# Four single PSUM banks handed out by the timetable, keys masked straight out of PSUM, and a new order of work in a fused attention and transformer kernel

## The chip, the cores and the metric

The kernel is one program on one core of a Trainium2 chip. The core has a matrix engine (TensorE, PE in the profile), a vector engine (VectorE, DVE), a scalar engine (ScalarE, ACT), a general engine (GpSimd, POOL) and a queue that issues DMAs (SyncE, SP). The metric is the device time of one execution, in microseconds (us), lower is better. Before the change the median of three runs is 1179.61 us (1179.2 to 1179.79).

## The reference, cut to what matters

The input is 16 sequences of 256 tokens with 128 features, in float32. All is computed from the layer-normed input `xn`, and three things are added.

```python
xn = _layernorm(x)
x + _L0_attn_ref(xn, ...) + _L0_ffn_ref(xn, ...)

# branch A: 16 heads of size 8, causal, over 256 tokens; rx is xn with rotary positions
q, k, v = rx @ Wq.T, rx @ Wk.T, xn @ Wv.T
out = softmax(causal(q @ k.T) / sqrt(8)) @ v @ Wo.T + bo

# branch B: two layers, 8 heads of size 64, windows of 64 tokens (each sees its own and the last)
h = shift_token(x); q, k, v = split(h @ wqkv)
q, k = l2norm(q) * qs, l2norm(k) * ks, rotated and scaled by position
x = x + softmax(q @ k.T) @ v @ wo
h = layernorm(shift_token(x)) * lg + lb; a, g = split(h @ w1 + b1)
x = x + (a * gelu(g)) @ w2 + b2
```

## The kernel before, in words

The batch is worked in eight turns of two sequences (512 tokens, four tiles of 128). There is no loop on the chip: the program is written out, and the order in which each engine meets its steps comes from a timetable. `TIMES` (lines 84 to 156) gives each step a time inside its turn, `PERIOD` (line 83) is the distance from one turn's times to the next one's, and `steps_of` (line 171) sorts every engine's steps by turn times `PERIOD` plus the step's time. So steps of neighbouring turns interleave. The numbers are used for nothing but the order: an engine runs its list in order, and waits at each step for semaphores.

The steps that this text names, with the lines of the kernel before (a step is named with its index, as `scores.12`; in the step `scores` the indices 0 to 11 are branch A, 12 to 15 the first layer of branch B, 16 to 19 the second):

- PE: `turn_x` and `turn_rx` transpose the normed and the rotated input (896, 902). `qk_a` makes branch A's queries and keys in one double bank (908). `v_a` makes its values (914). `proj_qk` and `proj_v` are branch B's projections of a tile (921, 927), `turn_k` and `turn_q` transpose keys and queries (934), `scores` adds the mask and multiplies (955 to 983), `turn_lo` and `turn_hi` transpose the probabilities (995), `values` multiplies by the values (1023 to 1036), `proj_a` and `wo` are the output projections (1044, 1051), and `centre`, `var`, `spread`, `up`, `down`, `final` are the second half of a layer (1057 to 1089).
- DVE: `mask_k` writes eight copies of branch A's keys, each with all but one head's rows set to zero (735, eight instructions per sequence, from the copy `KA` in SBUF). `sines` and `sums` are part of the rotary step and the norm (749, 755), `maxima` the negated row maxima of the scores (770), `evac_hi` and `evac_k` copies out of PSUM (778, 762), `newton_h` refines an inverse root (821 to 827), `hid` multiplies the two halves of the hidden layer (841).
- ACT: `exps` are the exponentials (597, 600), `evac_lo`, `evac_q`, `evac_v`, `evac_rx` and `evac_qk_a` copies out of PSUM (607, 581, 565, 540, 545 and 546), `copy_qk` and `square` (552, 558), `guess` and `guess_h` first guesses of inverse roots, `gelu` (630).
- POOL: `rotate` (457 to 462), `residual` adds a bias to the input kept for the end (466), `cosines`, `add_sines`, `scale` and the small `clamp` and `newton` work on a tile of queries and keys (474 to 499), `normalise` divides probabilities by their sums (505).

PSUM's eight banks of 512 columns are six places: two doubles (1024 columns), handed out in turn to `scores`, `proj_qk`, `qk_a` and `up`; two that are handed out in turn to all transposes, `proj_a`, `var` and `spread`; one (`single`) for `v_a`, `proj_v`, `wo`, `centre`, `down`, `final`; and one (`out`) for `values`. Each place has two semaphores, `filled` and `emptied`; `take` waits until the place's last user has been emptied, `full` waits for a fill, `taken` for an emptying (lines 358 to 372). The probabilities have three places in SBUF (`PROB`).

Twice the program does something for all turns at once. Before the very first `scores` PE folds a bias through 24 small matmuls (878), and before the first `maxima` DVE folds weights (`folded_weights`, 674 and 676).

## Time and profile before

| | |
|---|---|
| median of 3 runs | 1179.61 us |
| the profiled execution's own time | 1182.7 us |
| its span, first to last instruction | 1180.8 us |
| mean granted TensorE clock | 0.979 of full speed |
| VectorE busy | 838.5 us, 71% |
| ScalarE busy | 818.4 us, 69% |
| GpSimd busy | 660.3 us, 56% |

The profile was taken from one execution, whose time is 1182.7 us, 3.1 us above the median of the timed runs. "Busy" is the time in which an engine had an instruction in it. For PE a busy share near the whole says that matmuls follow each other; they overlap, so that four matmuls of 0.6 us each may take 1.9 us together. "Idle before" is time in which the engine had nothing in it, with the instruction whose end let it go on. The weight loads have a row of their own (PEld) and belong to the same queue as PE.

### The profile page before, as it was taken

Reading aid. Unit: us, or ns where it says so; the run is one execution under the profiler, and the core shown is the slowest. Engines: PE = TensorE matmul, PEld = TensorE weight load, DVE = VectorE, ACT = ScalarE, POOL = GpSimd, SP = SyncE. Lnnn points to the kernel's source line nnn. Section 1 sums busy time; section 2 is a strip of 40 time slices with the busy share of each in tenths; the row PEclk is TensorE's granted clock in tenths of the full one; section 3 lists DMA queues with packets and bytes.
Section 4 is the critical chain, followed back from the end, with each engine's and each line's share of the span. In section 5 each row is a group of like instructions: output and inputs, shape, how many; then the busy total and the mean of one; then the engine's idle time right before and its main releaser. Section 6 shows DMA issues by size and latency. Waiting matters only on the chain. (4 is left out here: it accounts for less than half of the span.)

```text
span 1180.8 us, 32366 instructions
## 1 busy us (share of the span) xinstructions
PE 1067.4 (90%) x12508; PEld 682.2 (58%) x12508; DVE 838.5 (71%) x1328; ACT 818.4 (69%) x2370; POOL 660.3 (56%) x651
## 2 busy tenths in 40 slices
PE   4699998999989999899989999899998999999986
PEld 1375664756646565565646556475664656566563
DVE  4766768677686677867678676876769677785662
ACT  3475876768676787766868577776867678686671
POOL 4831886229761497416874178722976149750570
PEclk9799998999999999999999999999999999999998
DMA  5000000000000000000000000000000000000000
GB/s 177 1 2 1 2 1 1 21 1 3 1 1 20 1 3 1 2 19 2 2 1 21 1 2 2 1 21 1 2 1 2 20 1 3 1 2 11 2 3 9
DMA packets 14946, 10.97 MB, mean 9 GB/s; under 512 B 3490, under 2 KB 14028, under 8 KB 14796
## 3 DMA queue, kind: packets, MB, share of 16 engines
q1 hardware_dynamic: 10572, 6.80, 2.0%
q10 hardware_dynamic: 4224, 2.10, 0.6%
q8 instruction: 103, 1.69, 0.6%
q14 instruction: 47, 0.39, 0.1%
HBM read 6.79 MB, written 2.10 MB: 8 GB/s over the span
## 5 line engine op out<-in xcount | busy, mean ns | idle before, releaser
L474 POOL TENSOR_TENSOR AN<-AN,COS_B 128x1024 f32<-128x1024 f32 x64 | 151.2, 2362 | 113.1 <-ACT SQ L558 113.1
L770 DVE TENSOR_REDUCE NMAX<-ps_double 128x8 f32<-128x1024 f32 (+1 forms) x160 | 193.5, 1218 | 29.2 <-PE ps_double L983 12.0
L995 PE MATMUL ps_turned<-CONST,PROB 128*128 128x128 f32 x1280 | 188.6, 279 | 10.9 <-POOL PROB L505 5.0
L600 ACT ACTIVATE PROB<-ps_double,NMAX 128x256 f32<-128x256 f32 (+1 forms) x512 | 168.2, 451 | 40.0 <-DVE NMAX L770 27.2
L505 POOL TENSOR_TENSOR PROB<-PROB,RSUM 128x1024 f32<-128x1024 f32 x64 | 121.1, 1902 | 119.1 <-DVE RSUM L782 119.1
L995 PEld LDWEIGHTS ps_turned<-CONST,PROB 128*128 128x128 f32 x1280 | 141.7, 141 | 75.6 <-issue 59.9
L597 ACT ACTIVATE PROB<-ps_double,NMAX 128x128 f32<-128x128 f32 x512 | 180.8, 401 | 5.2 <-DVE NMAX L770 4.3
L480 POOL TENSOR_TENSOR AN<-AN,T 128x1024 f32<-128x1024 f32 x64 | 151.6, 2369 | 0.0
L921 PE MATMUL ps_double<-WQKV,H 128*128 128x512 f32 x256 | 126.7, 619 | 12.2 <-ACT PROB L600 10.4
L607 ACT ACTIVATE PT<-ps_turned 128x512 f32<-128x512 f32 x160 | 98.3, 615 | 53.8 <-PE ps_turned L995 53.8
L552 ACT ACTIVATE AN<-ps_double 128x1024 f32<-128x1024 f32 x64 | 65.7, 1026 | 87.2 <-PE ps_double L921 87.2
L778 DVE COPY PT<-ps_turned 128x512 f32<-128x512 f32 x160 | 109.7, 685 | 22.4 <-PE ps_turned L995 21.9
L499 POOL TENSOR_TENSOR AN<-AN,NN 128x1024 f32<-128x1024 f32 x64 | 123.2, 1925 | 1.9
L597 ACT ACTIVATION_READ_ACCUMULATOR PROB<-ps_double,NMAX 128x1 f32 x512 | 123.3, 241 | 0.0
L1076 PE MATMUL ps_double<-HC,W 128*128 128x512 f32 (+1 forms) x192 | 97.5, 642 | 24.0 <-DVE HIDT L841 22.6
L457 POOL TENSOR_TENSOR RX<-XN,CONST 128x256 f32<-128x256 f32 x16 | 11.6, 724 | 175.8 <-DVE XN L718 175.8
L749 DVE TENSOR_TENSOR T<-ps_double,SIN_B 128x512 f32<-128x512 f32 x128 | 82.0, 682 | 29.2 <-issue 20.7
L965 PE MATMUL ps_double<-KMA,QA 64*64 64x256 f32 (+1 forms) x1536 | 100.4, 342 | 0.0
L735 DVE TENSOR_SCALAR KMA<-KA,CONST 128x256 f32<-128x256 f32 x128 | 93.4, 799 | 0.0
L934 PEld LDWEIGHTS ps_turned<-CONST,AN 128*128 128x128 f32 x512 | 58.8, 143 | 59.3 <-issue 29.7
L934 PE MATMUL ps_turned<-CONST,AN 128*128 128x128 f32 x512 | 74.9, 282 | 17.8 <-ACT QB L581 9.0
L755 DVE TENSOR_REDUCE NN<-SQ 128x16 f32<-128x1024 f32 x64 | 77.6, 1212 | 17.6 <-ACT SQ L558 17.5
(126 smaller groups left out, 2013.2 us busy)
## 6 DMA issues: line engine op xcount, KB each, us to landing
X<-in_L_attn_input SPq DMA_DIRECT2D x8, 256.0 KB, 3.1
out<-OUT ACTq DMA_DIRECT2D x8, 256.0 KB, 2.5
WQKV<-in_L_ffn_wqkv SPq DMA_DIRECT2D x2, 768.0 KB, 5.7
W<-in_L_ffn_w SPq DMA_DIRECT2D x2, 341.0 KB
KMA<-in_constants SPq DMA_DIRECT2D x1, 640.0 KB, 5.7
WO<-in_L_ffn_wo SPq DMA_DIRECT2D x2, 256.0 KB
CONST<-in_constants SPq DMA_DIRECT2D x1, 420.0 KB, 3.3
W<-in_L_ffn_w SPq DMA_DIRECT2D x4, 64.0 KB
```

What stands on the lines that cost most here:

```text
L474: pool.tensor_tensor(an, an, COS_B[:, layer, t % 2, :, None, :].to_broadcast([P, 2, HB, DB]), ALU.mult).then_inc(cosines_ready, 1)
L480: pool.tensor_tensor(an, an, T2[:, tile_slot(i, k) % 2, :], ALU.add).then_inc(rotated, 1)
L499: pool.tensor_tensor(an, an, NN[:, tile_slot(i, k) % 4, 6, :, None].to_broadcast([P, 2 * HB, DB]), ALU.mult).then_inc(qk_ready, 1)
L505: pool.tensor_tensor(p, p, RSUM[:, r, 0:2 * heads, None].to_broadcast([P, 2 * heads, 1024 // (2 * heads)]), ALU.mult).then_inc(shares_read ...
L597: ins = act.activation(p, b[:, c], ACT.Exp, bias=NMAX[:, r % 3, one], accum_out=SUM[:, r % 3, one])
L600: ins = act.activation(p, b[:, c], ACT.Exp, bias=NMAX[:, r % 3, one])
L770: dve.tensor_reduce(NMAX[:, double_slot(i, k) % 3, 0:2 * heads], b[:, :].rearrange("p (h k) -> p h k", h=2 * heads), AX_X, ALU.max, negate ...
L778: dve.tensor_copy(PT[:, double_slot(i, k) % 2, 1, :], b[:, :]).then_inc(empties("turn_hi", i, k), 1)
L921: ins = pe.matmul(b[:, n * INNER:(n + 1) * INNER], h, WQKV[:, k // TILES, n * INNER:(n + 1) * INNER], start=True, stop=True)
L934: ins = pe.transpose(b[:, c * P:(c + 1) * P], AN[:, tile_slot(i, k) % 3, n:n + P], IDENT)
L965: ins = pe.matmul(banks[half][out_rows, two, block], QA[rows, i % 2, t * P + 64 * q:t * P + 64 * q + 64], KMA[rows, h0 + two.start:h0 + tw ...
L995: ins = pe.transpose(b[:, n * P:(n + 1) * P], p[:, n * P:(n + 1) * P], IDENT)
```

## The change

Five things are changed together.

1. The places `turned0`, `turned1`, `single` and `out` become four equal places `single0` to `single3`. Which of them a step gets is fixed when the program is written: of the four (or of the two doubles) the one whose last user is emptied earliest by the timetable (`emptied_at`). `values` leaves its place's `filled` count alone, so a second count is kept.
2. Branch A's `qk_a` becomes two steps, `q_a` and `k_a`, each with a single place. ACT copies the queries out (`evac_qa`). The copy `KA` is gone: DVE masks the keys straight out of PSUM, in four `mask_k` steps of two instructions for both sequences at once (eight instructions of 512 elements in place of sixteen of 256).
3. `PROB`, `NMAX`, `SUM` and `RSUM` have four places in place of three.
4. The folding of bias and weights moves from the first `scores` and `maxima` to the first `var` and `newton_h`, and three waits on it go.
5. The timetable is new. `PERIOD` is 15482 (15795 before), and almost every step's time is another.

```diff
-PERIOD = 15795
+PERIOD = 15482
 TIMES = {
...
-    "residual": (6555,),
+    "residual": (17766,),
...
-DOUBLES, TURNED = ("scores", "proj_qk", "qk_a", "up"), ("turn_x", "turn_rx", "turn_k", "turn_q", "turn_lo", "turn_hi", "proj_a",
-                                                         "var", "spread")
-SINGLES = ("v_a", "proj_v", "wo", "centre", "down", "final")
+DOUBLE_BANKS, SINGLE_BANKS = ("double0", "double1"), ("single0", "single1", "single2", "single3")
+BANKS = DOUBLE_BANKS + SINGLE_BANKS
+DOUBLES = ("scores", "proj_qk", "up")
...
+def emptied_at(name, k):
+
+    if name == "values":
+        return TIMES["evac_ob"][k - A_DOUBLES] if k >= A_DOUBLES else TIMES["evac_oa"][k // 2]
+    return max(TIMES[by][3 if by == "mask_k" else k] for by in EMPTIED_BY[name])
...
+            bank = min(DOUBLE_BANKS if name in DOUBLES else SINGLE_BANKS, key=lambda n: free_from[n])
+            free_from[bank] = i * PERIOD + emptied_at(name, k)
             count[bank] += 1
-            self.turn[key] = (bank, count[bank])
+            fills[bank] += name != "values"
+            self.turn[key] = (bank, count[bank], fills[bank])
...
-        PROB = sb("PROB", [P, 3, 2, 512])
+        PROB = sb("PROB", [P, 4, 2, 512])
...
-                    act.activation(QA[:, i % 2, :], b[:, 0:N], ACT.Copy)
-                    act.activation(KA[:, :], b[:, N:2 * N], ACT.Copy).then_inc(empties("qk_a", i), 1)
+                elif name == "evac_qa":
+                    b = full(act, "q_a", i)
+                    if i >= 2:
+                        full(act, "scores", i - 2, A_DOUBLES - 1)
+                    act.activation(QA[:, i % 2, :], b[:, :], ACT.Copy).then_inc(empties("q_a", i), 1)
...
                 elif name == "mask_k":
-                    taken(dve, "qk_a", i)
+                    b = full(dve, "k_a", i)
                     if i:
-                        full(dve, "scores", i - 1, 6 * k + 5)
-                    for p in range(HB):
-                        dve.tensor_scalar(KMA[:, p, k, :], by_sequence(KA[:, :])[:, k, :], table("head")[:, p:p + 1], None,
-                                          ALU.mult).then_inc(masked_keys_ready, 1)
+                        full(dve, "scores", i - 1, 8 + k)
+                    for p in (2 * k, 2 * k + 1):
+                        ins = dve.tensor_scalar(KMA[:, p, :, :], by_sequence(b[:, :]), table("head")[:, p:p + 1], None, ALU.mult)
+                    ins.then_inc(empties("k_a", i) if k == 3 else masked_keys_ready, 1)
...
-                elif (name, i, k) == ("maxima", *plan.named["scores"][0]):
-                    folded_weights()
...
                 elif name == "newton_h":
                     b = full(dve, "var", i, k)
                     dve.wait_ge(hrstd_guess, nth("guess_h", i, k))
+                    if (i, k) == (0, 0):
+                        folded_weights(b)
...
-                    if (i, k) == plan.named["scores"][0]:
-                        fold_bias()
...
                     for t in range(TILES):
                         ins = pe.matmul(b[:, t:t + 1], HSQ[:, tokens(t)], MEAN[:, :], start=True, stop=True)
+                    if (i, k) == (0, 0):
+                        ins = fold_bias(b)
```

On GpSimd, at the program's start, this stands in a row before (RX and ROT are the rotated input, X the kept input, AN a tile of queries and keys, T its sine part, NN the small numbers of its norm):

```order
L459 TENSOR_TENSOR ROT<-XN,CONST 128x128 x2
L462 TENSOR_TENSOR RX<-RX,ROT 128x512
L466 TENSOR_TENSOR X<-X,BO 128x512
L474 TENSOR_TENSOR AN<-AN,COS_B 128x1024
L484 TENSOR_SCALAR NN<-NN 128x16
L480 TENSOR_TENSOR AN<-AN,T 128x1024
L474 TENSOR_TENSOR AN<-AN,COS_B 128x1024
L488 TENSOR_TENSOR NN<-NN 128x16
...
L480 TENSOR_TENSOR AN<-AN,T 128x1024
L499 TENSOR_TENSOR AN<-AN,NN 128x1024
```

And this of the change, at the same place:

```order
L472 TENSOR_TENSOR ROT<-XN,CONST 128x128 x2
L475 TENSOR_TENSOR RX<-RX,ROT 128x512
L487 TENSOR_TENSOR AN<-AN,COS_B 128x1024
L497 TENSOR_SCALAR NN<-NN 128x16
L493 TENSOR_TENSOR AN<-AN,T 128x1024
L501 TENSOR_TENSOR NN<-NN 128x16
...
L497 TENSOR_SCALAR NN<-NN 128x16
L512 TENSOR_TENSOR AN<-AN,NN 128x1024
L487 TENSOR_TENSOR AN<-AN,COS_B 128x1024 x2
```

`residual` (X<-X,BO) has left this place for the second turn, and the first tile's `scale` (AN<-AN,NN) now stands ahead of the second tile's `cosines` instead of behind its `add_sines`.

On VectorE, in a middle turn, around the masking of the keys, this stands before (KMA are the masked keys, KA the keys, HIDT what `hid` writes, NMAX what `maxima` writes):

```order
L832 TENSOR_TENSOR HC<-ps_turned,HC 128x512
L735 TENSOR_SCALAR KMA<-KA,CONST 128x256 x8
L841 SCALAR_TENSOR_TENSOR HIDT<-ps_double,B,GEL 128x512
L749 TENSOR_TENSOR T<-ps_double,SIN_B 128x16x32 x2
L755 TENSOR_REDUCE NN<-SQ 128x16
L841 SCALAR_TENSOR_TENSOR HIDT<-ps_double,B,GEL 128x512
L762 COPY KB<-ps_turned 128x4x128
L841 SCALAR_TENSOR_TENSOR HIDT<-ps_double,B,GEL 85x512
L770 TENSOR_REDUCE NMAX<-ps_double 128x8 x2
L735 TENSOR_SCALAR KMA<-KA,CONST 128x256 x8
```

And this of the change:

```order
L745 TENSOR_SCALAR KMA<-ps_single,CONST 128x512 x4
L780 TENSOR_REDUCE NMAX<-ps_double 128x8
...
L745 TENSOR_SCALAR KMA<-ps_single,CONST 128x512 x2
L846 TENSOR_TENSOR HC<-ps_single,HC 128x512
L792 RECIPROCAL RSUM<-SUM 128x8
L745 TENSOR_SCALAR KMA<-ps_single,CONST 128x512 x2
L759 TENSOR_TENSOR T<-ps_double,SIN_B 128x16x32 x2
L772 COPY KB<-ps_single 128x4x128
L736 COPY VA<-ps_single 128x8x2x8 x4
L855 SCALAR_TENSOR_TENSOR HIDT<-ps_double,B,GEL 85x512
L765 TENSOR_REDUCE NN<-SQ 128x16
```

The masking now stands in three pieces ahead of all three `hid` steps, instead of in two with the `hid` steps between them.

On PE, in the same stretch of a middle turn, this stands before:

```order
L1068 MATMUL ps_turned<-CONST,HRSTD 128x128 x4
L927 MATMUL ps_single<-WQKV,H 128x512
L934 MATMUL ps_turned<-CONST,AN 128x128 x4
L1076 MATMUL ps_double<-HC,W 128x512 x2
L921 MATMUL ps_double<-WQKV,H 128x512 x2
L927 MATMUL ps_single<-WQKV,H 128x512
L1076 MATMUL ps_double<-HC,W 128x512 x2
L1076 MATMUL ps_double<-HC,W 85x512 x2
L934 MATMUL ps_turned<-CONST,AN 128x128 x4
```

And this of the change, from behind `scores.12` to `proj_a`:

```order
L1077 MATMUL ps_single<-MEAN,HSQ 128x1 x4
L934 MATMUL ps_double<-WQKV,H 128x512 x2
L1085 MATMUL ps_single<-CONST,HRSTD 128x128 x4
L927 MATMUL ps_single<-WAT,XT 128x128 x4
L1093 MATMUL ps_double<-HC,W 85x512 x2
L947 MATMUL ps_single<-CONST,AN 128x128 x4
L1010 MATMUL ps_single<-CONST,PROB 128x128 x4
L1093 MATMUL ps_double<-HC,W 128x512 x2
L947 MATMUL ps_single<-CONST,AN 128x128 x4
L1010 MATMUL ps_single<-CONST,PROB 128x128 x4
L1093 MATMUL ps_double<-HC,W 128x512 x2
L1058 MATMUL ps_single<-WAT,OA 128x128 x4
```

The three `up` steps (HC,W) of a layer, two of which stood back to back, now have transposes between them, and `scores.12` has moved ahead of all of them, so that `turn_lo.12` (CONST,PROB) stands between the first and the second.

## Rows read from the trace of the kernel before

**Rows 1.** The page: TensorE's and the other engines' busy time, share, instructions.
```profile
PE 1067.4 (90%) x12508; PEld 682.2 (58%) x12508; DVE 838.5 (71%) x1328; ACT 818.4 (69%) x2370; POOL 660.3 (56%) x651
```

**Rows 2.** Busy by stretch: stretch us, PE, PEld, DVE, ACT, POOL, clock, DMA, GB/s.
```profile
718.40:858.30 139.90, 130.36 (x1562) 83.70 (x1561) 103.92 (x164) 102.20 (x296) 81.96 (x81) 1.00 0.02 6
10.20:154.50 144.30, 119.08 (x1353) 75.88 (x1353) 96.37 (x159) 90.52 (x264) 82.03 (x85) 0.91 0.07 21
```

**Rows 3.** Timeline, PE, where two turns begin: start us, duration us, engine, line.
```profile
718.39 0.41 PE L896 MATMUL ps_turned<-CONST,XN 128*128 128x128 f32 x2
...
858.27 0.41 PE L896 MATMUL ps_turned<-CONST,XN 128*128 128x128 f32 x2
```

**Rows 4.** Waits in that turn, 718.4 to 858.3: us in total, times, longest.
```profile
PE ps_double L1076 <- DVE HIDT L841: 3.2, 1, 3.2
...
PE ps_double L921 <- ACT PROB L600: 1.3, 2, 0.8
PE ps_turned L934 <- ACT QB L581: 1.3, 1, 1.3
...
PE ps_turned L1068 <- DVE HRSTD L827: 0.9, 1, 0.9
PEld ps_double L955 <- DVE KMA L735: 0.8, 1, 0.8
```

**Rows 5.** Timeline of a middle turn, 600 to 625 us.
```profile
603.64 0.60 PE L934 MATMUL ps_turned<-CONST,AN 128*128 128x128 f32 x4
...
606.07 7.38 DVE L735 TENSOR_SCALAR KMA<-KA,CONST 128x256 f32<-128x256 f32 x8
...
606.57 1.88 PE L1076 MATMUL ps_double<-HC,W 128*128 128x512 f32 x4
...
609.54 2.39 POOL L480 TENSOR_TENSOR AN<-AN,T 128x1024 f32<-128x1024 f32 x1
...
613.37 0.74 DVE L841 SCALAR_TENSOR_TENSOR HIDT<-ps_double,B,GEL 128x512 f32<-128x512 f32 x1
...
614.26 3.67 PE L1076 MATMUL ps_double<-HC,W 128*128 128x512 f32 x8 [3.23 <-DVE HIDT L841]
...
621.98 0.37 ACT L597 ACTIVATE PROB<-ps_double,NMAX 128x128 f32<-128x128 f32 x1
...
622.32 0.38 ACT L597 ACTIVATE PROB<-ps_double,NMAX 128x128 f32<-128x128 f32 x1
```

**Rows 6.** Line 735 alone (ns min/median/max), then groups of DVE instructions.
```profile
L735 DVE TENSOR_SCALAR KMA<-KA,CONST x128: 340/358/2455, 39.7 to 1046.3; 128x256 f32<-128x256 f32 x128
...
L770 DVE TENSOR_REDUCE NMAX<-ps_double 128x8 f32<-128x1024 f32 x96 | 117.0, 1220 | 23.9 <-PE ps_double L983 12.0 <-PE ps_double L976 9.1 <-PE ps_double L965 2.5
L778 DVE COPY PT<-ps_turned 128x512 f32<-128x512 f32 x160 | 109.7, 685 | 22.4 <-PE ps_turned L995 21.9
L735 DVE TENSOR_SCALAR KMA<-KA,CONST 128x256 f32<-128x256 f32 x128 | 93.4, 799 | 0.0
```

**Rows 7.** Timeline of the start, 5 to 62 us.
```profile
17.98 1.06 ACT L558 ACTIVATE SQ<-AN 128x1024 f32<-128x1024 f32 x1
...
23.79 1.26 POOL L466 TENSOR_TENSOR X<-X,BO 128x512 f32<-128x512 f32 x1 [8.82 <-DMA COLS<-in_L_ffn_b]
...
28.80 3.78 PE L908 MATMUL ps_double<-RXT,WAT 128*128 128x512 f32 x4 [7.00 <-ACT RXT L540]
...
37.92 1.11 PE L934 MATMUL ps_turned<-CONST,AN 128*128 128x128 f32 x4 [4.44 <-POOL AN L499]
...
50.41 2.29 DVE L676 TENSOR_SCALAR W<-W,COLS 128x682 f32<-128x682 f32 x1
...
54.52 1.12 PE L934 MATMUL ps_turned<-CONST,AN 128*128 128x128 f32 x4 [3.94 <-POOL AN L499]
```

**Rows 8.** A POOL group of the page, then one wait over the whole span.
```profile
L505 POOL TENSOR_TENSOR PROB<-PROB,RSUM 128x1024 f32<-128x1024 f32 x64 | 121.1, 1902 | 119.1 <-DVE RSUM L782 119.1
...
ACT PROB L600 <- PE ps_turned L995: 12.1, 8, 1.5
```

More of the change, by code:

```diff
@@ L175, in steps_of @@
     return [step[1:] for step in sorted(steps)]
[L178 to L181 removed]
+DOUBLE_BANKS, SINGLE_BANKS = ("double0", "double1"), ("single0", "single1", "single2", "single3")
+BANKS = DOUBLE_BANKS + SINGLE_BANKS
+DOUBLES = ("scores", "proj_qk", "up")
+EMPTIED_BY = {
+    "scores": ("exps",), "proj_qk": ("copy_qk", "sines"), "up": ("hid",), "turn_x": ("evac_x",), "turn_rx": ("evac_rx",),
+    "q_a": ("evac_qa",), "k_a": ("mask_k",), "v_a": ("evac_va",), "proj_v": ("evac_v",), "turn_k": ("evac_k",),
+    "turn_q": ("evac_q",), "turn_lo": ("evac_lo",), "turn_hi": ("evac_hi",), "proj_a": ("add_att",), "wo": ("add_wo",),
+    "centre": ("copy_h",), "var": ("newton_h",), "spread": ("norm_h",), "down": ("add_down",), "final": ("final_add",),
+}
 A_DOUBLES = 12
@@ L378, in empties, with nth_masked @@
             return emptied[plan.turn[name, i, k][0]]
+        def nth_masked(i, k):
+            return sum(n < 3 for _i, n in plan.named["mask_k"][:nth("mask_k", i, k)])
         def tokens(t):
```

253 lines of the change are left out of this document (122 added, 131 removed).

## The prediction

> **What bounds the kernel now.** I read the page's busy line first. TensorE holds 90% of the span, the others 56 to 71% [rows 1], so TensorE's queue sets the end, and another engine counts only where TensorE waits for it. The second view is the timeline's start of two neighbouring turns: 858.27 − 718.39 = 139.9 us, the length of a turn once the kernel has settled [rows 3]. The third is busy time by stretch. In that turn TensorE is busy for 130.4 us, which leaves 9.5 us idle at full clock. In the first turn it is busy for 119.1 of 144.3 us, which leaves 25.2 us idle, at a granted clock of 0.91 [rows 2]. The change removes no matmul, so it can win only those idle times and some half-clock time. The fourth view is the waits of the settled turn. 7.5 of the 9.5 us have names [rows 4]: 3.2 for `hid` (L841), 1.3 for `exps` to free a double bank, 1.3 for `evac_q`, 0.9 for `newton_h`, 0.8 for masked keys.
>
> **The masked keys.** The largest wait, 3.2 us, comes from the masking. In the timeline DVE works eight `mask_k` instructions from 606.07 for 7.4 us; the `hid` behind them starts at 613.37, and PE goes on at 614.26 [rows 5]. One such instruction takes 358 ns in the median but up to 2455, with a mean of 799 [rows 6]. The longest are as long as one GpSimd product (2.39 us [rows 5]): some of them stand until a GpSimd instruction has ended. Per turn the masking keeps DVE for 93.4 / 8 = 11.7 us. After the change it is 8 instructions of 512 elements out of PSUM. The trace has no such `tensor_scalar`, but it has a copy of 512 elements out of PSUM, which takes a steady 685 ns [rows 6]. I take 8 × 0.685 = 5.5 us. The bounds are 8 × 0.69 at one end and, if these too stood behind GpSimd, 11.7 us or more at the other. DVE then loses 6.2 us of 104 per turn, which by itself is worth nothing, because DVE has 36 us free. What it is worth is the 3.2 us that `hid` is late and the 0.8 us that PE waits for masked keys: 4.0 us per turn.
>
> The Trainium skill speaks both for and against this step. "SBUF — State Buffer", § Who interferes with whom, has DVE and GpSimd share one pair of ports as an exclusive lock, taken for a whole instruction by a `tensor_scalar` between SBUF operands but not by one that reads PSUM. By that rule the trace agrees with the 2455 ns. "VectorE: DVE Perf Modes", § Why PSUM operands drop a tier, says that float32 from PSUM runs at one element per cycle where SBUF runs at two. The trace agrees there too: 8 × 685 ns is the same 5.5 us as 16 undisturbed instructions of 340 ns. By the second rule alone nothing would be gained.
>
> **The other named waits.** A fourth place for probabilities lets `exps` start one `turn_hi` earlier; ACT waited for that 12.1 us in 8 times over the span [rows 8], at the place after which `evac_q` is late for PE (1.3 us [rows 4]). Four equal single banks let a fast-emptied place serve more steps; I find no wait in the settled turn that they end by themselves, and price them at nothing between −0.5 and +0.5 us per turn. Together the waits for `exps`, `evac_q` and `newton_h` are 3.5 us; I take half, 1.7 us, since the new order puts other steps there.
>
> **What is late next.** Behind `scores.12` the new order has, up to `turn_lo.12`, four 512-wide double-pass matmuls (8 × 0.43 = 3.4 us at the pitch (1.88 − 0.6) / 3 of [rows 5]), 24 narrow passes and four transposes (28 × 0.107 = 3.0 us, pitch (0.60 − 0.28) / 3): 6.4 us. The chain beside them is the maxima 1.22 [rows 6], eight exponentials at a pitch of 0.34 [rows 5] = 2.8, an inverse of about 0.2, `normalise` 1.90 [rows 8], and about 0.5 of hops: 6.6 us. That is tight by itself. From `k_a` to the first branch A scores PE has about 20 wide passes, 32 narrow ones, 16 transposes and `scores.12`, 15 us, and DVE's list there (eight masks, two reduces, `sines`, three `hid`, copies) is 14 to 15 us long. I charge 1.9 us per turn for new waits. The bounds are 0 and 7.5. Net per settled turn: 4.0 + 1.7 − 1.9 = 3.8 us. Seven turns: 26.6 us.
>
> **The start.** The first tile's `square` ends at 17.98 + 1.06 = 19.0, but its `cosines` start on POOL only after `residual`, which waits 8.8 us for the last weights and ends at 23.79 + 1.26 = 25.05 [rows 7]. With `residual` in the second turn, POOL starts 6.0 us sooner. The first `scale` also no longer stands behind the second tile's `cosines` and `add_sines` (2 × 2.37 = 4.7 us). So the first `turn_k` comes 10.7 us sooner than 37.92 [rows 7], and `evac_rx`, held by `guess.0` behind the same POOL steps, no longer keeps PE for 7.0 us. `normalise.0`, now between the second and third tile, takes 1.9 back. The folding of weights on DVE (two halves like the 2.29 us of [rows 7], about 5 us with the small ones) no longer delays the first `maxima`: another 5 us. Gross: 10.7 − 1.9 + 5 = 13.8 us, under the 15.7 us by which this turn is idler than a settled one (25.2 − 9.5 [rows 2]).
>
> Against it, the folding now stands in front of the first `newton_h`, where PE has only three transposes to do before `spread`. I charge 4 us (bounds 1.5, if the weights are scaled while GpSimd is idle, and 6). PE's 24 small matmuls cost the same in both places. Net at the start: −10 us, bounds −5 and −16. The end of the program, where nothing is left to interleave, keeps its order but for `proj_a`, which moves behind `up`: priced at 0, between −1 and +1.
>
> **The sum.** 1182.7 (the profiled execution) − 26.6 − 10 = 1146.1 us. The median is 3.1 us below the profiled execution, so I forecast 1143 us.
>
> **Rivals.** A measurement of this kernel can tell about 0.2%, 2.4 us, from no change.
>
> - *Only the start is won.* The settled turn gets back what it loses, because DVE's full list between `k_a` and the third `hid`, or `turn_lo.12`, becomes the wait. For it: both places are within 1 us of their cover, and all three `hid` now stand behind all masks. Against it: two such places would each have to be 2 us late in every turn. 1179.6 − 10 = 1170 us.
> - *All named waits go.* The settled turn keeps only the 2 us without a name: 9.5 − 2 = 7.5 us per turn. For it: no chain above is longer than its cover by more than 0.2 us. Against it: two dozen others must hold too. 1179.6 − 7 × 7.5 − 14 = 1113 us.
> - *Slower: the rotary chain hangs on the softmax.* `normalise.0` now stands on GpSimd between `scale.1` and `add_sines.2`. If `exps.12` is late, GpSimd stands, and with it the tiles 2 and 3, `turn_lo.12` and all of PE behind it. The 36.6 us won are gone once this costs 36.6 / 8 = 4.6 us per turn. If it costs one more `normalise` and one more product than that reserve allows, 6.2 us, the time is 1179.6 + 8 × 6.2 − 36.6 = 1193 us. For it: ACT has `copy_h` and `guess_h` ahead of `exps.12`. Against it: GpSimd is busy for only 82 of 140 us [rows 2].
> - *The masking does not get shorter.* If an instruction that reads PSUM but writes SBUF also stands behind GpSimd, eight of them may cost 8 × 1.2 us or more. Then 4.0 of each turn's gain goes, and the 1.9 is charged all the same: 1179.6 − 10 + 7 × 0.2 = 1171 us. The steady 685 ns of the copies speaks against it.
>
> **How the numbers follow.** The forecast has 0.60 (its own range 1125 to 1160), the start alone or masking unchanged 0.16, all waits gone 0.12, within 0.2% 0.03, slower 0.09. Faster is 0.60 + 0.16 + 0.12 = 0.88. The range 1120 to 1172 leaves out the slower tail, the no-change case and half of the best case, 0.18.
>
> **What would show it.** In the changed profile the masking instructions all last close to 0.69 us and never 2 us. DVE's busy time falls by about 50 us, PE's by next to nothing, and the settled turn is 136 us long. PE's wait for `hid` shrinks below 1 us per turn. GpSimd's first `cosines` start at 19 us, not 25, and the first `turn_k` at about 27 us. A wait of some 4 us shows once, before the first `spread`. The prediction is wrong if a turn still lasts 139 us or more, if a wait on `normalise` or `hid` of over 3 us comes back in every turn, or if masking instructions of 1 to 2 us are seen.

## The result: 1097 us, twice the gain that was forecast

The changed kernel takes 1097.32 us (1096.37 to 1097.96, 4 runs) against 1179.4 us (1178.66 to 1179.79) of the kernel before: a ratio of 0.9304, 95% interval 0.9288 to 0.932. The forecast was 1143 us with a range down to 1120. The direction was right. The size was not (82 us less where 36.6 were forecast), and the rival "all named waits go" (1113 us) also fell short.

The page of the profile after, busy time and granted clock by fortieth of the span:

```profile
PE 1043.2 (95%) x12508; PEld 684.0 (62%) x12508; DVE 787.6 (72%) x1264; ACT 812.1 (74%) x2362; POOL 657.8 (60%) x651
...
PEclk9898999999999999999999999999999999999988
```

Against [rows 1], PE does the same 12508 matmuls in a span that is 85.1 us shorter (1180.8 to 1095.7). VectorE lost 50.9 us of work, and its 64 masking instructions are as steady as forecast (nanoseconds min/median/max, then the group's sum and mean):

```profile
L745 DVE TENSOR_SCALAR KMA<-ps_single,CONST x64: 699/741/753, 31.9 to 950.1; 128x512 f32<-128x512 f32 x64
...
L745 DVE TENSOR_SCALAR KMA<-ps_single,CONST 128x512 f32<-128x512 f32 x64 | 44.0, 740 | 1.6 <-PE ps_single L921 1.4
```

The settled turn is where the time went. Busy time by stretch, first the settled turn, then the first one:

```profile
631.20:761.00 129.80, 127.99 (x1563) 83.95 (x1562) 97.86 (x156) 101.46 (x296) 81.72 (x81) 1.00 0.02 6
10.20:112.30 102.10, 88.39 (x930) 56.61 (x931) 65.15 (x119) 66.13 (x183) 52.46 (x54) 0.93 0.10 29
```

`turn_x` starts at 631.24 and 760.95, so a turn lasts 129.7 us, not 139.9 [rows 2, 3]: 10.2 us less, where 3.8 were forecast. PE's idle time fell from 9.5 to 1.8 us. That is 7.7 us, and a further 2.4 us came out of what the view calls busy: 130.4 us before, 128.0 after, for the same 1560 or so matmuls. The waits of PE in the settled turn, all that the view lists:

```profile
PE ps_single L1010 <- POOL PROB L518: 0.8, 2, 0.6
PE ps_double L934 <- DVE T L759: 0.3, 1, 0.3
PE ps_double L970 <- DVE T L759: 0.2, 1, 0.2
```

None of the waits of [rows 4] is left. The first turn has become shorter than a settled one, because the second now begins inside it (930 of PE's matmuls instead of 1353). Over seven turns the settled part is 7 × 10.2 = 71.4 us of the 85.1. The other 13.7 us have two parts. The second and the third turn of the kernel before are longer than its settled ones:

```profile
154.50:297.10 142.60, 133.10 (x1561) 84.57 (x1560) 102.61 (x164) 102.16 (x296) 81.74 (x81) 0.98 0.02 6
297.10:438.50 141.40, 131.78 (x1562) 84.26 (x1560) 103.15 (x164) 102.01 (x296) 81.83 (x81) 0.99 0.02 6
438.50:578.40 139.90, 130.32 (x1562) 83.66 (x1560) 104.04 (x164) 102.17 (x296) 81.93 (x81) 1.00 0.02 6
```

TensorE's granted clock is at its lower level, half of full speed, from 189.5 to 196.4 us and from 332.9 to 336.3. Each time PE has just waited 3.2 us for `hid`. Here is the second time, the wait first and then the stretch behind it:

```profile
332.89 5.37 PE L1076 MATMUL ps_double<-HC,W 128*128 128x512 f32 x8 [3.23 <-DVE HIDT L841]
...
332.90:336.30 3.40, 3.40 (x4) 1.40 (x5) 2.17 (x3) 0.00 (x0) 1.15 (x2) 0.50 0.00 0
```

The same wait stands in the five turns after these without such a stretch, so it doesn't always bring one. In the changed kernel the wait is gone, and every turn from the second on lasts 129.7 to 129.9 us at a clock of 1.00. So 4.2 us of the 13.7 are the clock. The start and the end together account for the other 9.5.

### The profile page after: what moved, and what is told of

Read it like the earlier page. It is cut to its first block, busy times and chain, and to the rows that moved or that the text cites. A ratio compares the mean times of both kernels' runs of the same rounds, so it can differ in the third digit from the quotient of the medians.

```text
span 1095.7 us, 32329 instructions
## 1 busy us (share of the span) xinstructions
PE 1043.2 (95%) x12508; PEld 684.0 (62%) x12508; DVE 787.6 (72%) x1264; ACT 812.1 (74%) x2362; POOL 657.8 (60%) x651
## 4 chain that ended last, share of the span: by engine, by line
PE 66%; POOL 13%; ACT 9%; issue 7%; DVE 5%; POOLq 0%; DVEq 0%; ACTq 0%
PE ps_single L1010 8%; PE ps_double L1093 8%; PE ps_double L980 6%; PE ps_double L934 6%; PE ps_single L1067 5%; PE ps_single L1050 5%; POOL PROB L518 5%; PE ps_single L1100 4%; PE ps_single L947 3%; POOL AN L487 3%; PE ps_double L970 3%; POOL AN L493 3%; PE ps_single L1037 2%; PE ps_single L940 2%; ACT PROB L610 2%
## 5 line engine op out<-in xcount | busy, mean ns | idle before, releaser
L1010 PE MATMUL ps_single<-CONST,PROB 128*128 128x128 f32 x1280 | 189.6, 280 | 14.9 <-POOL PROB L518 10.7
L1010 PEld LDWEIGHTS ps_single<-CONST,PROB 128*128 128x128 f32 x1280 | 144.4, 142 | 77.5 <-issue 42.5
L788 DVE COPY PT<-ps_single 128x512 f32<-128x512 f32 x160 | 107.9, 683 | 28.6 <-PE ps_single L1010 28.0
L610 ACT ACTIVATION_READ_ACCUMULATOR PROB<-ps_double,NMAX 128x1 f32 x512 | 117.4, 229 | 0.0
L620 ACT ACTIVATE PT<-ps_single 128x512 f32<-128x512 f32 x160 | 97.8, 611 | 24.7 <-PE ps_single L1050 10.6
L1093 PE MATMUL ps_double<-HC,W 128*128 128x512 f32 (+1 forms) x192 | 93.1, 616 | 0.8 <-DVE HC L846 0.8
L947 PEld LDWEIGHTS ps_single<-CONST,AN 128*128 128x128 f32 x512 | 60.2, 143 | 52.9 <-POOL AN L512 27.7
L947 PE MATMUL ps_single<-CONST,AN 128*128 128x128 f32 x512 | 81.1, 282 | 9.2 <-POOL AN L512 8.6
L1037 PE MATMUL ps_single<-PT,VA 128*32 128x128 f32 x1536 | 86.7, 282 | 0.0
L1041 PE MATMUL ps_single<-PT,CONST 128*32 128x128 f32 x1536 | 85.4, 275 | 0.5 <-issue 0.5
```

The lines of the kernel that those rows point to most:

```text
L610: ins = act.activation(p, b[:, c], ACT.Exp, bias=NMAX[:, r % 4, one], accum_out=SUM[:, r % 4, one])
L947: ins = pe.transpose(b[:, c * P:(c + 1) * P], AN[:, tile_slot(i, k) % 3, n:n + P], IDENT)
L1010: ins = pe.transpose(b[:, n * P:(n + 1) * P], p[:, n * P:(n + 1) * P], IDENT)
L1093: ins = pe.matmul(b[0:m, g * N:(g + 1) * N], W1[:, layer, g * HID + h0:g * HID + h0 + m], HC_[:, :], start=True, stop=True)
```

## The experiments

Three questions: what does each part of the change bring by itself, what holds the old order, and what is the start worth. "Settled turn" is always the distance of two `turn_x` late in the trace. Intervals are those of the ratio to the kernel before, timed beside it on the same chip. The changed kernel's own ratio was 0.9304 the first time and 0.9276 another time, so two ratios from different times can be told apart only if they differ by more than about 0.003.

### The parts of the change, one by one

**The masks.** In the kernel before, from the second turn on:

```
+    m = 1 if i else T
-    dve.tensor_scalar(KMA[:, p, k, :], by_sequence(KA[:, :])[:, k, :], ...)
+    dve.tensor_scalar(KMA[:, p, k, 0:m], by_sequence(KA[:, :])[:, k, 0:m], ...)
```

> The kernel before, in its own order, whose masked copies of the keys are from the second turn on made for one token of each sequence only (the other tokens keep the values of the first turn, so this part of the work is left out). It gives the most that cheaper masks can be worth in the old order. By the prediction's step on masks (3.2 us for `hid` and 0.8 us for masked keys per turn) the settled turn falls from 139.9 to 136 us and the total to 1179 - 7 x 4 = 1151 us. A rival holds that late masks also stand behind many short waits that no view names, and gives 133 us per turn or less, total about 1130 us. A third: the time is limited by the next chain right behind it, below 2 us per turn, total above 1165 us.

Measured: 1153.6 us, ratio 0.9749 (0.9735 to 0.9764), settled turn 136.4 us. That is 3.5 us less per turn, where the prediction's step says 4.0. Its waits of PE in the settled turn begin with these:

```profile
PE ps_double L922 <- ACT PROB L600: 1.3, 2, 0.8
PE ps_turned L935 <- ACT QB L581: 1.2, 1, 1.2
PE ps_turned L1069 <- DVE HRSTD L828: 0.9, 1, 0.9
PE ps_double L956 <- DVE T L750: 0.5, 1, 0.5
```

The 3.2 us for `hid` are gone from the list, and so are the 0.8 us of PE's weight loads for masked keys. Every other row of [rows 4] stands as it was. A wait that was removed did not come back elsewhere. The total fell by 2.5%, 30 us, which is more than 7 × 3.5: with the wait for `hid` the stretches at the lower clock in the second and third turn are gone as well (both turns at 1.00).

**The pool of banks.** The kernel before, its four single banks handed out by the due times. The edit also moves the folding to the first `var` and `newton_h`, as item 4 of the change does:

```
-    if name in DOUBLES: bank = f"double{double % 2}" ... elif name in TURNED: bank = f"turned{turned % 2}" ...
+    bank = min(DOUBLE_BANKS if name in DOUBLES else SINGLE_BANKS, key=lambda n: free_from[n])
```

> The kernel before, in its own order of work, with one change: its two banks for transposes, the one for single products and the one for outputs become one pool of four, each step being given the bank whose last user is due to be empty first. The masks, the three places for probabilities and the due times are those of before. Theory T (banks win nothing in an order made for fixed roles): 1179 us within 3 us, the settled turn 139 to 140.5 us. Rival S (the short waits for a bank of the right role add up to the part of the gain that no named wait explains, about 2 to 6 us per turn): 1138 to 1165 us, the settled turn 134 to 138 us.

Measured: 1185.14 us, ratio 1.0021 (1.0011 to 1.0032), settled turn 140.4 us. Rival S fell: by itself the pool costs 0.5 us per turn. The prediction had -0.5 to +0.5. But this turn is not at full clock, as the last but two of its numbers shows:

```profile
719.30:859.80 140.50, 132.04 (x1563) 84.10 (x1562) 103.18 (x164) 101.96 (x296) 82.05 (x81) 0.99 0.02 6
```

Behind each wait for `hid`, 3.3 us long in this kernel, the clock is at its lower level for 3.4 us or more. In the kernel before one such stretch made the third turn 1.5 us longer (141.4 against 139.9). An estimate from that: at full clock the pool would save some 1 us per turn.

**The fourth place.** The kernel before with `PROB`, `NMAX`, `SUM` and `RSUM` for four instead of three:

```
-        PROB = sb("PROB", [P, 3, 2, 512])
+        PROB = sb("PROB", [P, 4, 2, 512])
```

> The kernel before with a fourth place for probabilities and nothing else of the change (the masked keys' source shares its bytes with the rotated input, which costs GpSimd's `rotate` a wait for the masks). The prediction priced the place at half of 3.5 us per turn together with other waits. If `exps` on ACT wait for a place and hand that on to TensorE (1.3 us of `proj_qk` and 1.3 us of `evac_q`), the settled turn falls by 1 to 2.5 us, total 1162 to 1172 us. If the place is only what the new order needs in order to run, the settled turn stays at 139.9 us within 0.5 us and the total at 1179 to 1183 us.

Measured: 1180.42 us, ratio 1.0 (0.9986 to 1.0014), settled turn 139.9 us. ACT's one wait for a place in that turn (1.5 us in the kernel before) is gone from its list (its wait for `maxima` grew from 3.5 to 4.4 us), but PE's list has not moved by a tenth:

```profile
PE ps_double L1077 <- DVE HIDT L842: 3.2, 1, 3.2
PE ps_double L922 <- ACT PROB L601: 1.3, 2, 0.8
PE ps_turned L935 <- ACT QB L582: 1.3, 1, 1.3
PE ps_turned L1069 <- DVE HRSTD L828: 0.9, 1, 0.9
```

So in the old order ACT's wait for a place was not what made PE wait 1.3 us for `exps` and 1.3 for `evac_q`. The prediction had linked the two only because they stand next to each other.

**The structure without the table.** The changed kernel with the due times and the period of the kernel before (`"q_a": (8086,)`, `"k_a": (8087,)`, `"evac_qa": (9244,)` and `"mask_k": (10230, 10231, 12609, 12610)` put in beside them).

> The changed kernel with its pool of four single banks, its masks out of PSUM in four steps and its fourth place for probabilities, but with the due times (and the period) of the kernel before; only the entries that the structure needs are set beside them. Theory T (the order found for these resources is what wins): most of the gain stays away, the settled turn falls from 139.9 only by the masks' 4 us to about 136, the start stays as it was with `residual` ahead of the first `cosines`; 1179 - 7 x 4 = about 1151 us, bounds 1140 and 1160. Rival S (the structure by itself takes the waits away, the table only follows): settled turn at or below 132 us, total near 1110 us, and only the start's share is missing.

Measured: 1158.83 us, ratio 0.9793 (0.9776 to 0.9809), settled turn 136.7 us. Theory T held. Pool, fourth place and masks from PSUM together give 3.2 us per turn, about what cutting the masks gave alone (3.5). The table gives the other 7.0 us, and with the start another 58 us of the total by the two ratios (61.5 by the two medians, which were taken at different times). PE's waits in this turn, the first seven:

```profile
PE ps_double L970 <- DVE T L759: 0.9, 1, 0.9
PE ps_single L1085 <- DVE KB L772: 0.9, 1, 0.9
PE ps_single L1085 <- DVE HRSTD L841: 0.8, 1, 0.8
PE ps_single L1010 <- POOL PROB L518: 0.8, 1, 0.8
PE ps_double L934 <- ACT PROB L613: 0.7, 1, 0.7
PE ps_single L947 <- DVE HRSTD L841: 0.5, 1, 0.5
PE ps_double L970 <- DVE KMA L745: 0.4, 1, 0.4
```

All three helpers are among them. VectorE is named for the most, at four different steps and none over 0.9 us.

The table was not tried on the old structure, and the pool was not taken out of the new order. So the 7.0 us are what the table gives on the new structure, and how much of them needs the pool is not known. The next two experiments take the masks and the fourth place out of the new order.

**The masks in the new order.** The changed kernel, with ACT copying `k_a` to SBUF and VectorE masking from there. The copy lies in the bytes of `ROT`, so GpSimd's `rotate` also waits for the masks:

```
+    elif name == "evac_ka": ... act.activation(KA[:, :], b[:, :], ACT.Copy).then_inc(empties("k_a", i), 1)
-    dve.tensor_scalar(KMA[:, p, :, :], by_sequence(b[:, :]), ...)
+    dve.tensor_scalar(KMA[:, p, :, :], by_sequence(KA[:, :]), ...)
```

> The changed kernel with its new order, in which ACT copies the projected keys to SBUF (one more copy of about 0.7 us per turn) and VectorE makes the masked keys from that copy in sixteen instructions of 256 elements, as before the change, in the same four steps. If the masks out of PSUM are what the new order lives on, DVE is held behind GpSimd as it was (mean 799 ns instead of 358), 93 us instead of 44 over the span, and PE waits for masked keys and `hid` again: 4 to 6 us per turn, total 1097 + 30 to 45 = 1127 to 1142 us. If the new order has the slack to hide it, the total stays within 8 us of 1097 us.

Measured: 1114.15 us, ratio 0.9434 (0.9415 to 0.9453), settled turn 131.8 us, 2.1 more than the changed kernel. The cost is real but half of what was expected, so the new order seems to hide part of it. It is the cost of all three together: the masking, ACT's copy and the wait of `rotate`. The text on record says sixteen instructions of 256 elements; the kernel made eight of 512. They show both rules weighed in the prediction at once:

```profile
L753 DVE TENSOR_SCALAR KMA<-ROT,CONST x64: 435/482/2129, 32.7 to 965.5; 128x512 f32<-128x512 f32 x64
...
L753 DVE TENSOR_SCALAR KMA<-ROT,CONST 128x512 f32<-128x512 f32 x64 | 54.4, 902 | 6.4 <-ACT ROT L562 6.4
```

From SBUF the median is 482 ns, against 741 out of PSUM, yet the mean is 902: the longest, 2129 ns, last nearly as long as a GpSimd product (2.37 us). This is the lock of the Trainium skill ("SBUF — State Buffer", § Who interferes with whom), and the trace agrees. The form that is slower when undisturbed is the cheaper one here.

**The place in the new order.** With three places, three `exps` of the new order would wait for a `turn_hi` that PE does only later. So `turn_hi.3`, `.5` and `.6` were moved ahead, once with three places and once, as a control, with four:

```
     "turn_hi": (..., 16435, 
-        16776, 16991, 17700, 18382, ...)
+        16690, 16991, 17360, 17840, ...)
```

> The changed kernel with three places for probabilities instead of four. In its order three `exps` would then wait for a `turn_hi` that PE does only later, so `turn_hi.3`, `.5` and `.6` are moved ahead of `scores.8`, `up.2` and `proj_qk.5`; nothing else is changed. If the fourth place only allows this order (the work of PE does not wait much when it is in its place), the cost is small, under 1 us per turn: 1097 to 1105 us. If it is a source of the gain itself, as half of the `exps` wait in the prediction, 1.3 to 3 us per turn: 1107 to 1120 us.

> The changed kernel with its four places for probabilities, in which `turn_hi.3`, `.5` and `.6` stand where the kernel with three places has them (that one took 1235 us). If the lost 138 us come from the missing place, this kernel stays near 1097 us, up to 1110 us. If they come from TensorE being sent to these three steps too early, it takes nearly the same 1235 us, and the kernel with three places says nothing of the place.

Measured: three places 1235.09 us, ratio 1.0472 (1.0444 to 1.0499), turns of 147.0 to 148.5 us. Four places 1122.42 us, ratio 0.9507 (0.9491 to 0.9524), 132.9 us. (In both, `turn_hi.5` stands ahead of `turn_lo.5`. With three places that pair is then overwritten before its first half is turned, so this kernel computes other values there.) ACT's waits for a place, in one turn, with three places and in the changed kernel:

```profile
ACT PROB L613 <- PE ps_single L1010: 24.7, 6, 7.5
```

```profile
ACT PROB L613 <- PE ps_single L1010: 5.7, 3, 3.4
```

In the control ACT waits 1.9 us for a place. The settled turns of the two kernels, three places and then four:

```profile
719.30:867.80 148.50, 132.75 (x1563) 87.93 (x1561) 98.49 (x155) 100.79 (x295) 81.68 (x81) 0.97 0.02 5
```

```profile
646.90:779.90 133.00, 127.53 (x1563) 84.18 (x1561) 98.30 (x155) 101.15 (x295) 81.72 (x81) 1.00 0.02 6
```

Both expectations for these two kernels missed: the moved steps cost 25 us by themselves, and the missing place costs 113 us more. The same place was worth nothing in the old order. Part of the 113 us is the clock. With three places it is 0.97 to 0.98 in every turn after the first, with stretches at its lower level that follow waits of PE of 1.8 and 2.4 us; a stretch of the same length, 6.9 us, made the second turn of the kernel before 2.7 us longer. By that estimate 11 to 12 of the 14.1 us between 147.0 and 132.9 are waiting.

### What holds the old order

The settled turn of the structure with the old times has thirteen stalls of PE of over 0.25 us, 8.5 us in all from one start to the next. In the changed kernel there are seven, 2.8 us in all. That is 5.7 of the table's 7.0 us; the rest is in shorter ones.

**Moving PE's steps.** In the structure with the old times, eight PE steps that had to wait changed places with the one to three steps behind (or, for `proj_v.1`, ahead):

```
-    "proj_v": (8154, 9267, ...   "scores": (..., 12799, ... 20197, ...   "turn_lo": (..., 21647, ...
+    "proj_v": (8154, 9000, ...   "scores": (..., 13020, ... 20260, ...   "turn_lo": (..., 21680, ...
```

> The kernel with the new structure and the due times of before (136.7 us per settled turn, with thirteen stalls of TensorE of over 0.25 us, 8.5 us in all), in which the eight steps of TensorE that stand in front of such a stall's end are moved behind the one to three steps that follow them: `proj_v.1` ahead of `spread.1`, `scores.1` behind `turn_q.2`, `scores.13` behind `turn_q.3`, `scores.15` behind `turn_lo.1`, `spread.0` behind `values.3`, `scores.10` behind `values.7`, `proj_qk.7` behind `turn_q.5`, `turn_lo.16` behind `turn_x`. Theory L (each stall is a matter of its own place, one step of cover ends it): the settled turn falls by 3 to 5 us, to about 133 us, and the total from 1159 to about 1130 us. Theory G (the stalls show that the helpers as a whole run late against TensorE in this order, and only another order of all four engines helps): less than 1 us per turn, total 1152 to 1160 us, the stalls turn up elsewhere.

Measured: 1184.19 us, ratio 1.0035 (1.0024 to 1.0046), settled turn 139.5 us, 2.8 us longer. Theory L fell. The stalls were not ended but replaced. The largest is a wait that had not been in PE's list:

```profile
PE ps_single L945 <- POOL AN L510: 1.6, 1, 1.6
PE ps_double L1091 <- DVE HC L844: 1.1, 2, 0.8
PE ps_single L1035 <- issue: 1.0, 1, 1.0
```

The same was tried on the changed kernel, six steps, with the scaling of the folded weights on GpSimd:

> The changed kernel with the scaling of the first feed-forward weights on GpSimd and six steps of TensorE moved behind the one to three steps after them, each in front of one of the largest stalls left in the settled turn: `turn_lo.18`, `turn_k.2`, `turn_lo.19`, `scores.10`, `turn_lo.14`, `turn_k.6`. The stalls in front of these sum up to 2.7 us per turn. Theory L gives 1 to 2 us per turn, total 1097 - 3 - 10 = about 1084 us. Theory G gives nothing per turn: 1093 to 1097 us.

Measured: 1103.57 us, ratio 0.9352 (0.9329 to 0.9375), settled turn 130.6 us, 0.9 longer. Theory L fell here too. Each step that is moved also changes which bank the pool hands out behind it and when the helpers' steps can start.

**Making one helper faster.** In the structure with the old times GpSimd works from 804.39 to 843.07 us without a gap of any size, beginning here:

```profile
804.39 2.37 POOL L487 TENSOR_TENSOR AN<-AN,COS_B 128x1024 f32<-128x1024 f32 x1 [9.87 <-ACT SQ L571]
```

So each helper was relieved in turn, from the second turn on:

```
pool: +  m = 1 if i and layer else HB       # the product with the cosines for m of HB heads
act:  +  if i: p, c = p[:, 0:16], slice(c.start, c.start + 16)
dve:  +  m = 64 if i else 512               # the copy of turn_hi, m of 512 columns
```

> New structure, old due times (136.7 us per settled turn, 1158.8 us in all); from the second turn on GpSimd's product with the cosines is made for one of eight heads only in the four tiles of the second layer, so the other heads of these tiles stay unrotated (this part of the work is left out). It takes about 2 us off GpSimd's list in each of the four tiles, 8 us of the 38.7 us that it works without a gap there. Theory P (that list is what TensorE ends up waiting for, at the turn's end and through it everywhere): the turn falls by 3 to 6 us, total 1120 to 1140 us. Rival (the stalls belong to ACT's or VectorE's chains): the turn falls by under 1 us, only the stalls named after GpSimd's products go, total 1152 us or more.

> New structure, old due times; from the second turn on ACT's exponentials of the first branch are made for 16 keys per head only (the other probabilities keep older values, this part of the work is left out). Its 64 instructions per turn that take about 0.33 us each get shorter by a third to a half, 7 to 10 us of 101.6 us per turn. Theory P (GpSimd holds the old order): the turn falls by under 1 us. Rival A (double banks and probabilities come too late from ACT all through the turn): it falls by 3 us or more, total below 1138 us.

> New structure, old due times; from the second turn on VectorE's copies of the second half of the turned probabilities are made for 64 of 512 columns only (the others keep older values, this part of the work is left out). 20 copies of 0.69 us per turn become about 0.2 us, 9 to 10 us of 97.4 us per turn. Theory P: the turn falls by under 1 us. Rival D (VectorE's list, which empties the single banks and makes the maxima, is late all through the turn): it falls by 3 us or more, total below 1138 us.

> The changed kernel with the same cut on GpSimd (the product with the cosines for one of eight heads in the tiles of the second layer, from the second turn on; this part of the work is left out). Theory P (the new order hides GpSimd's list): the settled turn falls by under 0.7 us from 129.7, total 1092 to 1097 us. If GpSimd holds the new order as well, the turn falls by 1 to 3 us, total 1075 to 1090 us.

The settled turns, by stretch, in this order:

```profile
702.30:839.10 136.80, 130.09 (x1560) 83.45 (x1561) 99.02 (x156) 101.36 (x296) 74.32 (x81) 1.00 0.02 6
```

```profile
700.00:836.30 136.30, 130.03 (x1562) 83.47 (x1561) 97.47 (x156) 92.86 (x295) 81.75 (x81) 1.00 0.02 6
```

```profile
700.90:837.50 136.60, 130.25 (x1561) 83.25 (x1561) 88.44 (x156) 101.56 (x295) 81.67 (x81) 1.00 0.02 6
```

```profile
629.30:758.30 129.00, 127.02 (x1562) 84.17 (x1561) 98.09 (x156) 101.08 (x296) 74.14 (x81) 1.00 0.02 6
```

Totals: 1156.78, 1154.37 and 1157.82 us (ratios 0.9785, 0.9765 and 0.9794, each within 0.0018), against 0.9793 without a cut. The changed kernel with GpSimd's cut: 1089.66 us, ratio 0.9217. Taking 7.4 us of GpSimd's work, 8.7 of ACT's or 8.9 of VectorE's out of a turn of the old order shortens it by 0, 0.4 and 0.1 us. All three theories fell, P among them: the 38.7 us without a gap on GpSimd hid nothing that PE needed sooner. In the changed kernel GpSimd's cut shortens the turn by 0.7 us, between the two values expected, and what follows the last `turn_x` by 1 to 3 us; the total falls by 7 to 10 us by the ratios. So GpSimd's work holds the new order a little, and the old one not at all. With GpSimd's cut in the old order PE's wait for ACT at `proj_qk.7` grew. Of this stretch, first without the cut, then with it:

```profile
819.87 1.95 PE L934 MATMUL ps_double<-WQKV,H 128*128 128x512 f32 x4 [0.74 <-ACT PROB L613]
```

```profile
820.63 1.96 PE L935 MATMUL ps_double<-WQKV,H 128*128 128x512 f32 x4 [1.35 <-ACT PROB L614]
```

What is shown: neither some 9% less work for any one helper nor the eight moves of PE's steps together free the old order. Relief for several helpers at once, and the eight moves one by one, were not tried. What is left is the way the four lists stand against each other, a dozen short chains that each miss their step by 0.3 to 1.1 us. That is reached by leaving out the others, and no run shows it by itself. Which moves of the table matter most stays open. A kernel that takes one engine's list from one table and the rest from the other can't be run, since the lists then wait for each other in a ring (worked out from the lists for all four engines, both ways).

### The start

`"residual": (6555,)` became `(17766,)` in the kernel before, and `(17766,)` became `(2100,)` in the changed one.

> The kernel before with one due time changed: `residual` on GpSimd stands in the second turn instead of ahead of the first `cosines`. The prediction's step gives the first `cosines` at 19 instead of 25 us and the first `turn_k` 6 us sooner. If that carries through to PE's later work, the total is 1179 - 6 = 1173 us; with the `guess.0` on ACT freed as well up to 1169 us. A rival: the order behind it has another wait that ends at the same time (the second tile ahead of the first `scale`, the folding of weights on DVE), and the total falls by under 2 us.

> The changed kernel with `residual` back ahead of the first `cosines` on GpSimd, where it waits for the last weights. By the prediction's term the first `cosines` start 6 us later, and as PE has nothing else there, the total is 1097 + 6 = 1103 us. If the slack further on in the first turn (PE stalls 3.6 us behind the first `var` in the changed kernel) takes it up, the loss is 2 to 4 us.

Measured: 1177.38 us, ratio 0.9948 (0.9933 to 0.9963), which by the ratio is 6.1 us less, as the first reading has it, and 1101.57 us, ratio 0.9335 (0.9316 to 0.9354) against 0.9304 and 0.9276, which is 4 to 7 us more. That doesn't tell the two readings of the second kernel apart. Its first turn lasts 106.4 us against 102.1 and 101.0 in two executions of the changed kernel. In the kernel before, the first `turn_k` then stands 5.8 us ahead of its 37.92 us [rows 7]:

```profile
32.16 1.12 PE L934 MATMUL ps_turned<-CONST,AN 128*128 128x128 f32 x4 [6.28 <-POOL AN L499]
```

**The folding.** First only the scaling of the weights went from VectorE to GpSimd, ahead of the second turn's `rotate`. Then PE's 24 small products also went into the bank of the first `turn_k`, and their addition ahead of `evac_k.0`:

```
+    if (name, i, k) == ("turn_k", 0, 0):
+        fold_bias(take(pe, name, i, k)).then_inc(bias_folded, 1)
+        pe.wait_ge(weights_ready, 2)
```

> The changed kernel with the scaling of the first feed-forward weights on GpSimd ahead of the second turn's `rotate`, instead of on VectorE ahead of the first `newton_h`. The prediction charges 4 us for the folding in front of the first `spread`; the trace of the changed kernel shows 8.5 us of stalls from 81 to 91 us, of which 3.5 us are lost against the order before. If DVE's share is their cause, the total is 1097 - 3 = 1094 us. If GpSimd's work there (or the small vectors made from the products) ends last all the same, no change within 1.5 us, or up to 3 us slower since GpSimd's product is slower than VectorE's.

> The changed kernel with the folding taken from the first `var` and `newton_h`: TensorE's 24 small products go into the bank of the first `turn_k`, where TensorE waits 4.95 us for GpSimd's first `scale`; VectorE adds them to the biases ahead of `evac_k.0`, where it waits 2.66 us; GpSimd scales the weights ahead of the second turn's `rotate`, after 18 us of idling. Nothing else is moved. If the 8.5 us of stalls around the first `spread` come from the folding, 4 to 6 us go there and nothing comes back: total 1097 - 5 = 1092 us. If a later wait in the first turns takes the room (as the changed kernel gave back 3.5 us of its start), the total falls by under 1.5 us.

> The changed kernel once more, unchanged, as the standard for the variant beside it: 1097 us within 2 us.

Measured: 1096.88 us, ratio 0.929 (0.927 to 0.931); 1090.98 us, 0.9235 (0.9215 to 0.9255); and the changed kernel beside the latter 1095.81 us, 0.9276 (0.9258 to 0.9294). The 1090.98 us are the median of four executions (1089.69 to 1092.44). A fifth took 4694.71 us and is left out; with it the median is 1092.27. The first is no gain that can be told. With GpSimd scaling, PE waits 2.1 us for the first `newton_h` where it waited 1.1 in one execution of the changed kernel and 1.5 in another:

```profile
PE ps_single L1088 <- DVE HRSTD L844: 2.1, 1, 2.1
```

The second is 4.8 us faster by the ratios than the changed kernel beside it, as its first reading expected (4 to 6). The two intervals nearly touch (0.9255 and 0.9258), so it is by a little the fastest of the kernels that do all the work. Its one profiled execution is the one of 4694.71 us, so where the 4.8 us went is not shown. Up to 2.5 us may be the 24 products themselves, which in the changed kernel take 2.53 us of PE's time at 81.88 us and here stand where PE would wait.

Between the folding and the first `up` something else can be lost, too. In the profiled execution of the changed kernel the granted clock is at its lower level around PE's wait for the first `newton_h`, which ends at 87.26 us:

```profile
85.20:92.00 6.80, 5.75 (x66) 5.04 (x68) 5.75 (x21) 5.32 (x15) 0.17 (x1) 0.50 0.00 1
```

In the other profiled execution, and with the scaling on GpSimd, it is at 1.00 there, though the wait is longer.

## Why the prediction was wrong, by its own steps

- **The masks** (4.0 us per turn): right. 3.5 us with the masking cut in the old order, 3.2 with the whole new structure, 0.74 us per instruction instead of the 0.685 that was taken, none above 0.753. GpSimd no longer lengthens them. What the step left out is the clock behind the wait for `hid`: 4.2 us in the second and third turn.
- **The other named waits** (half of 3.5 us) and **What is late next** (1.9 us charged): this is the step that failed. Together they made the turn 0.2 us longer in the forecast, and the table made it 7.0 us shorter. Two things were wrong in it. First, every wait not tied to an edit was taken as fixed, or as half won at best, although the table re-places every step. Second, the new waits were charged from two chains counted in the order, `turn_lo.12` (6.6 against 6.4 us) and VectorE's list. In the trace after, the three waits of PE that are left last 1.3 us together, and none is for `hid` or the masked keys or stands at `turn_lo.12`.
- **The reserve**: 9.5 us of idle time, 7.5 with names, was taken as the most that could be won from a turn at full clock. 10.2 were. A matmul's end is modelled, and a short wait behind it is counted as busy. Narrow passes have a pitch of 0.107 us and a duration of 0.27 or more, so up to about 0.17 us of each wait is invisible. From start to start the old turn has twelve stalls of over 0.25 us, 11.3 us in all, the new one seven with 2.8 us. The Trainium skill says that matmul busy time is not a good measure of how close a kernel is to the limit ("Perfetto Trace Analysis", § Identifying the Most-Contended Engine). The trace agrees, with 130.4 and 128.0 us for the same matmuls.
- **The start** (10 us net, 13.8 gross): right as far as it can be told, with 9.5 us for start and end together. GpSimd's first `cosines` start at 19.20 and the first `turn_k` at 27.51, as forecast (19 and about 27), and `residual` alone is worth the 6 us that it was given. The sign "a wait of some 4 us before the first `spread`" did not come: it is 1.1 us, and 1.5 in another execution. Whether the charge of 4 us was too high is open, since taking the folding away won 4.8 us, up to 2.5 of which are the products that the charge did not count.

```profile
19.20 2.37 POOL L487 TENSOR_TENSOR AN<-AN,COS_B 128x1024 f32<-128x1024 f32 x1 [4.05 <-ACT SQ L571]
...
27.51 1.11 PE L947 MATMUL ps_single<-CONST,AN 128*128 128x128 f32 x4 [4.95 <-POOL AN L512]
```

- **The end** (0 ± 1): not separable from the start, since the order overlaps the turns more deeply (`turn_x` of the second turn at 112.3 us, not 154.5). What follows the last `turn_x` grew from 182.6 to 205 us.
- **The sum**: 7 × 10.2 + 13.7 = 85.1 us instead of 7 × 3.8 + 10 = 36.6. Of the 48.5 us that were missed, 44.8 are the settled turn, and 4.2 are the lower clock of two early turns, less the 0.5 us by which start and end fell short.
- **The rivals**: "all named waits go" (1113 us, 0.12) came nearest and failed by the reserve alone. "Only the start is won", "the rotary chain hangs on the softmax" and "the masking does not get shorter" are refuted by the settled turn, by a longest wait on `normalise` of 0.6 us in PE's own list (1.1 in that of its weight loads), and by the 741 ns. The range ended at 1120 because half of that rival was left outside it.

## What to carry to other kernels

A new order of all engines is not the sum of its local moves. Moving the eight steps that waited cost 2.8 us per turn in the order in which a new table won 7.0, and taking 9% of a helper's work out won 0.4 us at best (0.7 in the new order). Where a table re-places everything, the forecast should reach down to the work of the bounding engine from start to start, not to the idle time that a view names. And a buffer has no price of its own: the same fourth place was worth nothing in one order and 14 us per turn in another, part of it through the clock. A wait of 3 us can cost more than 3 us: here the clock fell behind some of them, and such a stretch made a turn 1.5 to 2.7 us longer.

## What the runs showed of the hardware

A VectorE `tensor_scalar` of 128x512 float32 took 482 ns in the median out of SBUF but 902 in the mean (435 to 2129) in a kernel whose GpSimd is busy for 82.4 of 131.9 us per turn, and 741 ns (699 to 753) out of PSUM in the median. PE's wait of 3.2 us for `hid` was followed by 3.4 to 6.9 us at the lower clock in two of seven turns of one execution, and by none in the other five. In one execution of the last variant each wide matmul pass took 2.65 to 2.73 us from one start to the next instead of 0.43, and 1.68 us from about 3000 us on, at a shown clock of 1.00 and with ACT at its usual speed (its 128x128 exponentials 384 ns, against 389). No other execution of any kernel here took so long. The whole took 4694.71 us. Nothing in the trace says why.
